# A two-layer sequence block on one core: the loop over sequences as a software pipeline, shared norm preparation, one PSUM bank per expert

**Profile.** One profiled execution on the slowest core, in us unless ns is written; L12 is line 12 of the kernel. 1 busy time (PEld: TensorE's weight loads), 2 busy tenths in 40 slices (PEclk: granted clock), 3 DMA queues, 4 the chain that ended last, 5 costly groups with the idle time before them and its releaser, 6 DMA issues.

```text
span 95.0 us, 1905 instructions
## 1 busy us (share of the span) xinstructions
PE 81.3 (86%) x484; PEld 68.7 (72%) x484; DVE 73.3 (77%) x261; ACT 58.8 (62%) x160; POOL 54.2 (57%) x102
## 2 busy tenths in 40 slices
PE   5989996956979999999995999599999999999200
PEld 4558642533849999999994998599999999999100
DVE  1069799998879999997998899798573571687980
ACT  3224568848791946279518950995698658669140
POOL 0003426054603924888588768968867967999500
PEclk9999999999999999999999999999999999999975
DMA  1898800027858349527802880387497387001011
GB/s 49 240 275 240 261 14 0 0 33 187 280 136 242 129 111 244 150 38 234 272 19 62 248 237 7 103 247 212 115 244 174 90 255 223 13 7 52 3 55 56
DMA packets 12618, 13.20 MB, mean 139 GB/s; under 512 B 1216, under 2 KB 8128, under 8 KB 12608
## 3 DMA queue, kind: packets, MB, share of 16 engines
q1 hardware_dynamic: 12320, 12.82, 48.2%
q10 hardware_dynamic: 288, 0.26, 1.0%
HBM read 12.03 MB, written 1.05 MB: 138 GB/s over the span
## 4 chain that ended last, share of the span: by engine, by line
PE 31%; DVE 28%; POOL 15%; issue 9%; ACT 8%; DMA 5%; ACTq 0%; DVEq 0%; POOLq 0%
PE bank L328 13%; PE bank L344 11%; POOL rstd L866 7%; DVE k_inv L552 6%; DMA wkvqc<-in_wkvqc 5%; PE bank L265 4%; DVE stats L583 3%; ACT z L441 3%; ACT x L441 3%; POOL zg L899 2%; DVE y L651 2%; DVE o_t L570 2%; DVE u L710 2%; POOL x_b L887 2%; POOL shift L869 2%
## 5 line engine op out<-in xcount | busy, mean ns | idle before, releaser
L328 PE MATMUL bank<-x_t,w1b 128*128 128x256 f32 x128 | 30.8, 384 | 0.0
L866 POOL TENSOR_TENSOR rstd<-var_eps,neg_half 128x2 f32<-128x2 f32 x22 | 17.6, 801 | 20.4 <-DVE var_eps L588 20.4
L344 PE MATMUL bank<-w,h_t 128*128 128x128 f32 x240 | 29.2, 275 | 0.0
L344 PEld LDWEIGHTS bank<-w,h_t 128*128 128x128 f32 x240 | 28.8, 192 | 0.5
L462 ACT ACTIVATE h_t<-bank,w1b 128x256 f32<-128x256 f32 x64 | 25.5, 476 | 4.3 <-PE bank L328 4.3
L328 PEld LDWEIGHTS bank<-x_t,w1b 128*128 128x128 f32 x128 | 23.0, 190 | 2.6
L441 ACT ACTIVATE x<-res,shift,rstd 128x128 f32<-128x128 f32 x16 | 7.0, 486 | 12.8 <-POOL shift L869 12.7
L552 DVE RECIPROCAL k_inv<-k_sum 128x256 f32<-128x256 f32 x8 | 13.9, 1742 | 0.0
L860 POOL TENSOR_TENSOR kv<-k_exp,v_sb 128x256 f32<-128x256 f32 x8 | 6.1, 764 | 8.7 <-ACT v_sb L429 8.7
L273 PE MATMUL bank<-xt,wkvqc 128*128 128x512 f32 x18 | 8.6, 593 | 0.0
L651 DVE SCALAR_TENSOR_TENSOR y<-bank,w_top,x_b 128x256 f32<-128x256 f32 x8 | 3.8, 481 | 5.4 <-POOL x_b L887 5.4
(11 more groups left out here) (62 smaller groups left out, 121.1 us busy)
## 6 DMA issues: line engine op xcount, KB each, us to landing
w1b<-in_w1b SPq DMA_DIRECT2D x16, 258.0 KB, 3.1
w<-in_w SPq DMA_DIRECT2D x16, 256.0 KB, 3.8
b<-in_b SPq DMA_DIRECT2D x16, 64.0 KB, 3.6
out<-fin SPq DMA_DIRECT2D x8, 128.0 KB, 1.9
xt<-in_xt SPq DMA_DIRECT2D x3, 256.0 KB, 4.9
x_tok<-in_x SPq DMA_DIRECT2D x1, 768.0 KB, 7.0
xt<-in_xt SPq DMA_DIRECT2D x2, 128.0 KB, 3.9
x_tok<-in_x SPq DMA_DIRECT2D x1, 256.0 KB, 4.8
```

Of the source, the lines that this page charges most:

```text
L328: mm = pe.matmul(h_ps[k][c // 2][:, (c % 2) * S:(c % 2 + 1) * S], w1b[s][:, c * D:(c + 1) * D], x1_t[b % R][:, :], start=True, stop=True)
L344: mm = pe.matmul(out_ps[b % 2][:, k * S + t * D:k * S + (t + 1) * D], h_t[k][:, c, t * 128:(t + 1) * 128], w2[s][:, c, :], start=(c == 0), ...
L866: nc.gpsimd.tensor_tensor(rstd[n][b % R][:, :], var_eps[n][b % R][:, :], neg_half[:, :], ALU.pow).then_inc(rstd_ok[n], 1)
```

**Starting point.**

| what | before |
|---|---|
| time, median of 3 | 96.44 us |
| profiled execution: time, span in the trace | 96.75 us, 95.0 us |
| PE, DVE, ACT, POOL busy | 81.3, 73.3, 58.8, 54.2 us |
| granted PE clock, mean | 0.982 of full |
| HBM traffic | 138 GB/s over the span |

**Task.**

```python
# X: 8 sequences x 256 tokens x 128; 8 experts, hidden width 512, top 2
def attn(X):
    V = X @ Wv
    K = exp(X @ Wk)
    S = cumsum(K * V, axis=1) / (cumsum(K, axis=1) + 1e-6)
    return (S * sigmoid(X @ Wq)) @ Wc

def ffn(x):
    rw = softmax(x.mean(axis=1) @ Wr + br)             # one routing decision per sequence
    tk_w, tk_i = top_k(rw, 2)
    tk_w = softmax(tk_w)
    out = sum_k tk_w[k] * (gelu(x @ W1[tk_i[k]] + b1[tk_i[k]]) @ W2[tk_i[k]] + b2[tk_i[k]])
    return layernorm(out + x) * gamma + beta

x = layernorm(X + attn(X))       # norm 0 below
x = layernorm(x + ffn(x))        # norms 1 (inside ffn) and 2 (outermost) below
```

**Change tried.**

- Per iteration, attn_out, transpose, evacuation and router now all handle sequence b + 3, in one iteration that starts at b = -1 and takes the place of a part of the hand-written head.
- Norm 0 of sequence g, norm 1 of g - 4 and norm 2 of g - 5 form group g: one instruction each for variance plus epsilon, negated mean, inverse root and shift.
- Each expert k has its own PSUM bank for its output (before: two banks taken in turn by sequences, both experts in one); the first half of the weighted sum then waits for the first expert only.
- The router's softmax has one subtraction from tanh's denominators (both orders at once), a sum taken as a by-product of a scaling, and one instruction for both weights; the maximum enters tanh as a bias.
- Stores of the output stand two fetches later in SP's list (b - 5 in place of b - 3).

The core of the diff. In the four loops and heads (PE, ACT, DVE, POOL) the removed lines are left out: they stand in the listing above.

```diff
+    GROUP_LAG = (0, 4, 5)
...
+        def members(g):
+            own = [(n, g - GROUP_LAG[n]) for n in range(3)]
+            return [(n, b) for n, b in own if 0 <= b < (B if n == 0 else B - 1)]
...
-                if k == 0 and b < 2:
-                    pe.wait_ge(q_tanh_ok, pieces(GB * (G - 2 + b)))
-                if k == 0 and b >= 2:
-                    pe.wait_ge(y_ok, b - 1)
+                if b == 0:
+                    pe.wait_ge(q_tanh_ok, pieces(GB * (G - 2 + k)))
+                else:
+                    pe.wait_ge(y0_ok if k == 0 else y_ok, b)
                 for t in range(NT):
                     for c in range(NF):
-                        mm = pe.matmul(out_ps[b % 2][:, k * S + t * D:k * S + (t + 1) * D],
+                        mm = pe.matmul(out_ps[k][:, t * D:(t + 1) * D],
...
             project_v(3)
             project_q(3)
             transpose_x1(1)
             router(1)
+            for b in range(-1, B):
+                if b >= 0:
+                    up(b, 1)
                 if b + 3 < B:
                     attn_out(b + 3)
+                if b >= 0:
+                    down(b, 0)
                 if b + 1 < B:
                     up(b + 1, 0)
+                if b + 3 < B:
+                    transpose_x1(b + 3)
+                if 0 <= b < B - 1:
                     down(b, 1)
+                if b + 3 < B:
+                    router(b + 3)
             down_last(B - 1)
...
-                act.wait_ge(shift_ok[n], b + 1)
+                g = b + GROUP_LAG[n]
+                act.wait_ge(shift_ok, g + 1)
                 for t in range(NT):
-                    a = nc.scalar.activation(dst[:, t, :], src[:, t, :], ACT.Identity, bias=shift[n][b % R][:, t:t + 1],
-                                             scale=rstd[n][b % R][:, t:t + 1])
+                    a = nc.scalar.activation(dst[:, t, :], src[:, t, :], ACT.Identity,
+                                             bias=shift[g % R][:, n, t:t + 1], scale=rstd[g % R][:, n, t:t + 1])
...
-                act.wait_ge(top_d_ok, b + 1)
-                nc.scalar.activation(th8[b % R][:, :], top_d[b % R][:, :], ACT.Tanh, scale=0.5).then_inc(th8_ok, 1)
+                act.wait_ge(neg_half_top_ok, b + 1)
+                nc.scalar.activation(th8[b % R][:, :], top[b % R][:, :], ACT.Tanh, bias=neg_half_top[b % R][:, :],
+                                     scale=0.5).then_inc(th8_ok, 1)
             def router_tanh2(b):
-                act.wait_ge(dp_ok, b + 1)
-                nc.scalar.activation(th2[b % R][:, :], dp[b % R][:, :], ACT.Tanh, scale=0.5).then_inc(th2_ok, 1)
-            def root(n, b):
-                act.wait_ge(stats_ok[n], b + 1)
-                nc.scalar.activation(std[n][:, :], stats[n][b % R][:, :, 2], ACT.Sqrt, bias=eps_col[:, :],
+                act.wait_ge(gap_ok, b + 1)
+                act.wait_ge(isum8_ok, b + 1)
+                nc.scalar.activation(th2[b % R][:, :], gap[b % R][:, :], ACT.Tanh,
+                                     scale=isum8[b % R][:, :]).then_inc(th2_ok, 1)
...
+            for b in range(-1, B + 1):
+                if 0 <= b < B:
                     gelu(b, 1)
+                if b + 2 < B:
+                    router_tanh8(b + 2)
+                if b + 1 < B:
+                    router_tanh2(b + 1)
                 if b + 3 < B:
                     norm1(b + 3)
                 if b + 1 < B:
                     gelu(b + 1, 0)
+                if b + 3 < B:
+                    evacuate_x1t(b + 3)
+                if 1 <= b and b - 1 < DVE_NORM2:
+                    norm2(b - 1)
+                if b >= 2:
+                    norm3(b - 2)
+                if b == B - 1:
+                    nc.scalar.activation(sqrt_warm[:, :], ones[:, 0:1], ACT.Sqrt)
+            root(1)
+            root(2)
...
-            def prepare_norm(n, b):
-                dve.wait_ge(stats_ok[n], b + 1)
-                nc.vector.tensor_scalar(var_eps[n][b % R][:, :], stats[n][b % R][:, :, 2], 1.0 / D, LN_EPS, ALU.mult,
-                                        ALU.add).then_inc(eps_ok[n], 1)
-                negate_mean(n, b)
+            def prepare_norms(g):
+                own = members(g)
+                first, end = own[0][0], own[-1][0] + 1
+                for n, b in own:
+                    dve.wait_ge(stats_ok[n], b + 1)
+                nc.vector.tensor_scalar(var_eps[g % R][:, first:end, :], stats[g % R][:, first:end, :, 2], 1.0 / D, LN_EPS,
+                                        ALU.mult, ALU.add).then_inc(eps_ok, 1)
+                nc.vector.tensor_scalar(neg_mean[g % R][:, first:end, :], stats[g % R][:, first:end, :, 1], -1.0, None,
+                                        ALU.mult).then_inc(neg_mean_ok, 1)
...
-                nc.vector.tensor_scalar(top_d[b % R][:, :], top[b % R][:, :], top[b % R][:, 0:1], None,
-                                        ALU.subtract).then_inc(top_d_ok, 1)
+                nc.vector.tensor_scalar(neg_half_top[b % R][:, :], top[b % R][:, 0:1], -0.5, None,
+                                        ALU.mult).then_inc(neg_half_top_ok, 1)
...
-            def exp_value(b):
+            def exp_gap(b):
                 dve.wait_ge(inv8_ok, b + 1)
-                nc.vector.tensor_scalar(exp8[b % R][:, :], inv8[b % R][:, :], 2.0, -1.0, ALU.mult,
-                                        ALU.add).then_inc(exp8_ok, 1)
+                nc.vector.tensor_tensor(gap[b % R][:, :], inv8[b % R][:, 0:2], inv8[b % R][:, 1::-1],
+                                        ALU.subtract).then_inc(gap_ok, 1)
             def exp_sum(b):
-                dve.wait_ge(exp8_ok, b + 1)
-                nc.vector.tensor_reduce(sum8[b % R][:, :], exp8[b % R][:, :], AX.X, ALU.add).then_inc(sum8_ok, 1)
+                dve.wait_ge(inv8_ok, b + 1)
+                nc.vector.tensor_scalar(exp8[b % R][:, :], inv8[b % R][:, :], 2.0, -float(E), ALU.mult, ALU.add,
+                                        accum_out=sum8[b % R][:, :]).then_inc(sum8_ok, 1)
...
-            def top_two_apart(b):
-                dve.wait_ge(isum8_ok, b + 1)
-                nc.vector.scalar_tensor_tensor(out=dp[b % R][:, :], in0=exp8[b % R][:, 0:1],
-                                               scalar=exp8[b % R][:, 1:2], in1=isum8[b % R][:, :],
-                                               op0=ALU.subtract, op1=ALU.mult).then_inc(dp_ok, 1)
             def top_weights(b):
                 dve.wait_ge(th2_ok, b + 1)
-                nc.vector.tensor_scalar(w_top[b % R][:, 0:1], th2[b % R][:, :], 0.5, 0.5, ALU.mult, ALU.add)
-                nc.vector.tensor_scalar(w_top[b % R][:, 1:2], th2[b % R][:, :], -0.5, 0.5, ALU.mult,
+                nc.vector.tensor_scalar(w_top[b % R][:, :], th2[b % R][:, :], 0.5, 0.5, ALU.mult,
...
+            prepare_norms(1)
             attend(2)
             exp_denominator(0)
             exp_inverse(0)
+            exp_gap(0)
             exp_sum(0)
+            exp_sum_inverse(0)
+            for b in range(-1, B):
+                last, older, soon, attn, far = b - 1, b - 2, b + 2, b + 3, b + 4
+                if last >= 0:
                     combine_second(last)
                     pair_stats(1, y[last % 2], last, y_ok, last + 1)
+                if soon < B:
+                    add_br(soon)
+                    sort_logits(soon)
+                    find_experts(soon)
+                    below_top(soon)
+                if older >= 0:
+                    add_x1(older)
+                    pair_stats(2, u[older % 2], older, u_ok, older + 1)
                 if attn < B:
                     add_x(attn)
                     pair_stats(0, res1[attn % R], attn, res1_ok, attn + 1)
+                prepare_norms(b + 3)
+                if b + 1 < B:
+                    top_weights(b + 1)
+                if far < B:
+                    sum_keys(far)
+                if soon < B:
+                    exp_denominator(soon)
                 if far < B:
                     invert_keys(far)
                 if soon < B:
+                    exp_inverse(soon)
                 if far < B:
                     sum_kv(far)
                 if soon < B:
+                    exp_gap(soon)
+                    exp_sum(soon)
                 if far < B:
                     gate_kv(far)
+                if last == DVE_NORM2:
+                    center(last)
+                    scale_center(last)
+                if b >= 0:
+                    combine_first(b)
+                if soon < B:
+                    exp_sum_inverse(soon)
                 if far < B:
                     attend(far)
+            pair_stats(2, u[(B - 2) % 2], B - 2, u_ok, B - 1)
+            prepare_norms(B - 2 + GROUP_LAG[2])
+            for t in range(NT):
+                combine_last(B - 1, t)
+            pair_stats(1, y[(B - 1) % 2], B - 1, y_last_ok, NT)
+            negate_last_mean(1)
+            center(B - 1)
+            scale_center(B - 1)
```

(219 more changed lines are left out.)

54 lines of the change are left out of this document (6 added, 48 removed).

**Effect.** The kernel now needs 7.7% more time.

The changed kernel took 103.66 us (median of 4 runs, 103.21 to 104.56) against 96.31 us before: ratio 1.077, 95% interval [1.068, 1.086], slower by about 7.4 us. Where runs of one kernel lie more than 1.5% apart, its time is given from the faster ones, and the others are named. The profiled execution took 103.21 us with a span of 101.3 us; busy PE 83.2, DVE 70.7, ACT 60.4, POOL 50.3 us. DVE and POOL do less work than before (73.3 and 54.2 us); the span grew by waiting, and PE is busy for longer with the same 484 matmuls.

A forecast was written before the change was run, and what follows sets the result against it. PE was taken to bound the kernel from the fourth iteration on, at 7.91 us each. Sum: 96.44 + 3.7 (head) - 3.0 (iterations) + 1.0 (inverse root) - 0.2 (tail) = 97.9 us, range 95.7 to 99.8.

The forecast's parts named there:

- The head costs 3.7 us by its order: Head: sequence 2's later residual sum delays the first GELU and router; up of sequence 1's second expert starts near 37.8, not 34.16 us.
- Three iterations become PE bound, 3 x 7.91 us, a gain of 3.0 us: Three iterations from 34.16 us: less DVE work and shorter combine waits cut 26.72 us to 23.73 us.
- The power is paid by the element, or by the instruction; half of 0.7 us an iteration: POOL's inverse root: if by element, norm 0 is late, about 0.7 us per full iteration; half over three to four, 1.0 us.
- The tail keeps its order, -0.2 us: Tail after the loop: same order with one pair of small instructions less, a gain of 0.2 us.

**Why the prediction was wrong.**

The forecast was 97.9 us, slower by 1.5 us, range 95.7 to 99.8; measured were 103.66 us. The side was right, the size a fifth of the real one. In the traces the change cost 5.0 us in the head (forecast 3.7), 0.8 us in the four iterations after it (forecast: a gain of 3.0, of which POOL's power takes back 1.0) and 0.5 us in the rest (forecast: a gain of 0.2). So most was missed in the iterations, 2.8 us.

The main cause of the slowdown is the new head, with 5.0 of the 6.3 us between the two traces: sequence 2's residual sum, norm, transpose and router now stand between the engines and the first experts, and in the waits that PE has there its clock fell to 0.50 of full. With the old order of that head put back and the loop left as changed, the kernel took 99.4 us instead of 103.66 in the two runs whose mean granted clock was 0.98; two others, at 0.96 and 0.95, took 100.5 and 100.8 us. With the order, the inverse root split by norm, PE kept busy in the head and the last square root moved forward, the changed kernel took 96.52 us, against 96.3 us before (ratio 1.002, 95% interval 1.000 to 1.005). Together these four cover the loss, though not part by part: the head is still 1.1 us longer than before in its trace, and the four iterations are 1.1 us shorter (33.36 against 34.47 us).

- *The head costs 3.7 us by its order.* The mechanism was right: PE was forecast to be held until 29.7 us ahead of sequence 0's second expert and started it at 29.31. But the sum ended at 37.8 us for up of sequence 1's second expert, which came at 39.16, because each of PE's groups was taken at its full-clock time. With the clock kept at full and the order unchanged it came at 37.50 us, near the sum; with the order put back as well, at 35.42 (before the change: 34.16). So the order itself is worth 2.1 us there, or 2.4 us at the low clock; 1.3 us stay with both undone and were not taken apart.
- *Not in the sum: PE's clock.* The waits of the new head left PE busy for 0.60 and 1.44 us of two stretches of 2 us; then its clock was granted at 0.50, and a group of eight matmuls took 3.55 us, not 1.89. With constant matmuls in those waits the clock stayed at 1.00 and the kernel took 101.54 us: 2.1 us less. This step was missing altogether; the kernel before kept the full clock through its head, with PE busy for 0.88 and 1.23 us of the same stretches, so its profile gave no sign of how near the fall was.
- *Three iterations become PE bound, 3 x 7.91 us, a gain of 3.0 us.* This step failed. The first three took 8.69, 9.02 and 9.01 us, 26.72 us together and as long as before (26.55 us). The change puts attn_out and transpose of one sequence into the same iteration (before, they stood one apart), so norm 0's way through DVE, POOL and ACT became a ring closed through PE in 9.01 us. With norm 0's inverse root taken alone the two middle ones still took 8.42 and 8.51 us: 0.45 us of the way is a DVE scan beside POOL's power, and DVE's own list has no room (with the scan moved they took 8.92 and 8.93 us, with the chain of waits on DVE). The gain was also taken 0.2 us too large, from two views whose times for the same group differ (60.71 and 60.88 us).
- *The power is paid by the element, or by the instruction; half of 0.7 us an iteration.* By the element: 0.70, 1.02 and 1.33 us for 2, 4 and 6 elements a partition, that is 0.16 us an element and 0.39 us fixed, so the six cost 0.63 us more, near the forecast, though the power of six took 1.78 us beside a DVE scan and not over 2 us. Taking norm 0's two elements first gave back 1.9 us over four iterations. The term should have been whole, not halved; and its half over three to four iterations is 1.05 to 1.4 us, where the sum has 1.0.
- *The tail keeps its order, -0.2 us.* It did not keep it: the square root for norm 1 of the last sequence now stands on ACT behind two norm activations of the sequence before, which wait for POOL, and the trace from sequence 5's second expert to its end came out 0.5 us longer. With the root ahead of them DVE's way from that norm's statistics to its end took 3.63 us in place of 4.47, and that part of the trace 26.05 us, 0.3 us less than before the change: the term is near once the order is kept.

Open: moving the square root gave back 1.4 us between medians, 1.0 us between the two traced runs and 0.84 us on DVE's way in them; the remainder was not taken apart. How fast the new loop is without any collision of DVE and POOL is not known; with the power split it is 1.1 us shorter over four iterations than the old one, but which part of the change gives that was not tested. The smaller softmax, the bank for each expert and the later stores were never undone by themselves.

**What to carry to other kernels.**

When a loop is made uniform by starting it one round earlier, write out the first round engine by engine: what stood ahead of the first expensive work now stands in front of it, and a wait there can also lower PE's clock for the work behind it. When small instructions are merged to save issue time, ask which member is on the path: it now waits for the slowest input and pays for all the elements. And count the handovers between two PE instructions of the same sequence within one iteration; if they close a ring, their sum is the iteration.

**What the runs showed of the hardware.**

- POOL's power on tiny tiles costs by the element: 0.70, 1.02, 1.33 us for 2, 4, 6 elements a partition, while a product took 0.20 us for each of these sizes.
- A DVE scan with two inputs slows POOL and is slowed: the power took 1.15 us in place of 0.70 beside it, the scan 1.21 us in place of 0.68 beside POOL's sum. DVE's reciprocal beside the power cost nothing (0.71 us), and the scan beside the power kept its 0.68 us. "GPSIMD Engine Reference" of the Trainium skill (Specifications) says that GpSimd shares its SBUF interfaces with VectorE and that the two contend when VectorE's instruction is in a 2-port mode or has two SBUF inputs; the scan and the reciprocal fit that.
- In the changed kernel PE was idle for at most 1.40 us at a time between 10 us and the fall of its clock near 22 us. Where it fell and how long it stayed differed between near-equal kernels: 3.13 and 3.55 us for the first two up groups in the changed kernel, 1.89 and 3.76 us in the one with the scan moved.
